# Graph transformer on one core: the edge-to-rank one-hot as one VectorE instruction per chunk

## What was changed

`place_edges` writes all 16 tiles of a chunk in one `tensor_tensor` of 128x2048, which is called once, behind the second quarter of scores. TensorE's wait for it counts one signal for each chunk in place of four. The values are the same.

```diff
-            def place_edges(dve, c, b, i, q):
+            def place_edges(dve, c, b, i):
                 dve.wait_ge(s_used[b], ONE + i)
-                dve.tensor_tensor(to_rank[:, b, q * QT:(q + 1) * QT], lane[:].unsqueeze(1).broadcast_to([P, QT, P]),
-                                  local_c[:, ds(c * CT + q * QT, QT)].unsqueeze(2).broadcast_to([P, QT, P]), ALU.is_equal
+                dve.tensor_tensor(to_rank[:, b], lane[:].unsqueeze(1).broadcast_to([P, CT, P]),
+                                  local_c[:, ds(c * CT, CT)].unsqueeze(2).broadcast_to([P, CT, P]), ALU.is_equal
                                   ).then_inc(s_to[b], 1)
...
-                for q in range(4):
-                    place_edges(dve, 0, 0, 0, q)
+                place_edges(dve, 0, 0, 0)
...
-                            if q in (1, 2):
-                                place_edges(dve, c + 1, 1 - b, i + b, 2 * q - 2)
-                                place_edges(dve, c + 1, 1 - b, i + b, 2 * q - 1)
+                            if q == 1:
+                                place_edges(dve, c + 1, 1 - b, i + b)
...
-                        pe.wait_ge(s_to[b], (i + 1) * 4)
+                        pe.wait_ge(s_to[b], i + 1)
```

## What the kernel has to compute

```python
def gt_layer(x, ntype, etype, src, dst, Wk, Wq, Wv, Wa, Watt, Wmsg, pri, skip, g, b):
    ...
    kw = kT[src, :, etype]
    m = vT[src, :, etype]
    a = jnp.einsum('ehd,ehd->eh', kw, q[dst]) * pri[:, etype].T / SQRT_D
    att = edge_softmax(a, dst, n)
    msg = (m * att[:, :, None]).reshape(-1, H * HS)
    hag = jax.ops.segment_sum(msg, dst, num_segments=n)
    ...
```

## The kernel as it stood

| | before |
|---|---|
| time, median of 3 runs | 6846.97 us (6843.81 to 6849.09) |
| profiled execution, its own time | 6849.88 us |
| its span | 6848.1 us |
| busy: PE, DVE, ACT, POOL | 3916.7, 3827.3, 1428.3, 3948.8 us |
| gathers of the edge stage (L912), busy | 3077.3 us, 3136 instructions |
| `to_rank` pieces (L961), busy | 509.2 us, 792 instructions |

### One profiled run, no edit

How to read it: one execution, slowest core, us unless ns; L and a number is a source line. 1 busy time by engine, 2 the same in 40 slices (tenths; PEclk the granted TensorE clock), 3 DMA queues, 4 the chain that set the end, 5 groups by cost and what they waited for, 6 DMA issues and landing times. The chain is left out here.

```text
span 6848.1 us, 80997 instructions
## 1 busy us (share of the span) xinstructions
PE 3916.7 (57%) x18423; PEld 2900.1 (42%) x18424; DVE 3827.3 (56%) x6446; ACT 1428.3 (21%) x3714; POOL 3948.8 (58%) x4007
## 2 busy tenths in 40 slices
PE   0107886666666666664307886666666666664311
PEld 0102223555555555553202223655555655653110
DVE  1315555666666666665385554666666666665373
ACT  0003442111111111112103443111111111112111
POOL 0454334777777777773304334777777777774305
PEclk9559998667667767666558998676766666776555
DMA  2214997676666777664104998666666666674101
GB/s 68 51 41 173 411 408 296 184 184 193 184 185 191 184 185 188 187 183 111 32 18 150 411 408 304 186 191 184 186 188 186 186 191 185 187 191 115 32 3 35
DMA packets 433241, 1228.51 MB, mean 179 GB/s; under 512 B 152983, under 2 KB 222570, under 8 KB 357425
## 3 DMA queue, kind: packets, MB, share of 16 engines
q0 software_dynamic: 223248, 853.51, 38.7%
q1 hardware_dynamic: 146097, 148.81, 12.0%
q10 hardware_dynamic: 63360, 221.74, 8.5%
HBM read 574.03 MB, written 649.66 MB: 179 GB/s over the span
## 5 line engine op out<-in xcount | busy, mean ns | idle before, releaser
L912 POOL DMA_INDIRECT kv_e<-table_d,row_s x3136 | 3077.3, 981 | 989.6 <-issue 982.0
L1081 PE MATMUL sum_ps<-pv,to_rank 128*128 128x136 f32 x6272 | 1228.5, 381 | 299.1 <-DVE pv L999 299.1
L1081 PEld LDWEIGHTS sum_ps<-pv,to_rank 128*128 128x128 f32 x6272 | 1190.0, 285 | 355.8 <-issue 355.8
L1047 PE MATMUL qe_ps<-q_w,of_rank 128*128 (+1 forms) x6336 | 1108.1, 333 | 389.2 <-DVE kq L978 312.2
L1047 PEld LDWEIGHTS qe_ps<-q_w,of_rank 128*128 128x128 f32 x6336 | 959.8, 233 | 514.1 <-issue 478.5
L978 DVE TENSOR_TENSOR kq<-kv_e,qe_ps 128x512 f32<-128x512 f32 x784 | 535.9, 684 | 1076.3 <-DMA kv_e<-table_d,row_s 1076.1
L808 PE MATMUL k_ps<-edge_w,kv_t 64*128 64x512 f32 x1568 | 809.8, 628 | 163.7 <-DVE piece L818 160.1
L808 PE MATMUL v_ps<-edge_w,kv_t 64*128 64x512 f32 x1568 | 808.3, 629 | 0.0
L818 DVE COPY piece<-k_ps 128x512 f32<-128x512 f32 x784 | 532.0, 689 | 444.2 <-SPq L779 305.8
L764 POOL DMA_INDIRECT table_d<-piece,t_row x392 | 373.8, 954 | 652.7 <-DVE piece L818 634.8
L1033 ACT COPY sums<-sum_ps 128x408 f32<-128x408 f32 (+1 forms) x1176 | 523.3, 462 | 1015.4 <-PE sum_ps L1081 1014.2
(11 more groups left out here) (268 smaller groups left out, 3320.7 us busy)
## 6 DMA issues: line engine op xcount, KB each, us to landing
part_d<-sums ACTq DMA_DIRECT2D x196, 1088.0 KB, 5.1
local_b<-local_d SPq DMA_DIRECT2D x200, 512.0 KB
kv_e<-table_d,row_s POOLq DMA_INDIRECT x3136, 2.8
q_w<-q_d SPq DMA_DIRECT2D x200, 64.0 KB
table_d<-piece,t_row POOLq DMA_INDIRECT x392, 7.8
flag<-start_d SPq DMA_DIRECT2D x392, 8.0 KB
q_d<-zero SPq DMA_DIRECT2D x50, 64.0 KB
max_d<-ends_max ACTq DMA_DIRECT2D x196, 1.0 KB, 4.4
```

The source lines that it names most:

```text
L912: pool.indirect_dma_start(out=kv_e[:, b, t, :], out_offset=None, in_=table_d, in_offset=bass.IndirectOffsetOnAxis(ap=row_s[:, b, t:t + 1], ...
L1047: last = pe.matmul(qe_ps[:, t * D:(t + 1) * D], of_rank[:, b, t, :], rows, start=True, stop=True)
L1081: last = pe.matmul(sum_ps[:, n % 3, (t - t0) * REC:(t - t0 + 1) * REC], to_rank[:, b, t, :], pv[:, b, t, :], start=True, stop=True)
```

## On the chip

New time over old: 1.0371, so slower.

| | before | after |
|---|---|---|
| time, median of 8 runs each | 6849.92 us (6843.81 to 6856.10) | 7104.77 us (7095.57 to 7110.91) |
| ratio of after to before, 95% interval | | 1.0371 (1.0360 to 1.0383) |
| profiled execution, span | 6848.1 us | 7101.6 us |
| gathers of the edge stage, busy | 3077.3 us | 3332.3 us |
| VectorE busy | 3827.3 us | 3777.7 us |

A forecast was written before the change was run, and what follows sets the result against it. The prediction took GpSimd's edge-stage gathers as the bound, 20.75 us a chunk, with VectorE a follower. The estimated 90 us of VectorE savings lay off the path, so the sum was 0: 6846 us, range 6838 to 6855.

The forecast's parts named there:

- paced by GpSimd's gathers: Edge stage: GpSimd issues gathers one after another, 1.297 us each, 4067 us over 196 chunks; VectorE follows.
- sum 0: Edge stage: VectorE's saved time lies off the path and becomes a longer wait for the gathers; no change, 6846 us.
- The other side: Edge-stage gathers: the long instruction holds overlapped ones, 0.26 us on two a chunk, 102 us, so 6949 us; slower 0.07.
- the argument against it: Edge stage: a gather that started under the present pieces, of the same operation and types, took 0.95 us.
- 2.25 was estimated: One-hot on VectorE: one 128x2048 instruction should take about 2.25 us where four pieces take 2.7.
- 90 was estimated: One-hot on VectorE: some 0.45 us saved a chunk, 90 us of VectorE time in all.
- The third quarter's product came later: Third quarter of scores: TensorE gets its product 0.9 us later, then waits for the fourth quarter's scores anyway.

## Looking back

### Why the prediction was wrong

**What set the time.** The prediction said that the edge stage is paced by GpSimd's gathers, at 1.297 us for each of 3136, and that VectorE follows. That was right: in every kernel tried the time moved as the gathers' busy time did, to within 2 us.

**The step that failed.** The prediction then went on to "sum 0", since no time of VectorE lies on that path. The pacing engine hardly waits for a signal of another engine (982.0 of its 989.6 us idle before the gathers are its own issue), but its instructions are held by what VectorE is executing. The main cause of the measured 254.9 us is this: while VectorE runs the one-hot with both inputs in SBUF, a gather that has started is held until that instruction ends, and needs 0.82 us more. One instruction of 2.28 us is longer than the 1.25 us from one gather to the next, so it caught one gather in every chunk, 198 for 198 instructions, and held it for 1.51 us on the mean; four pieces of about 0.65 us had lost 0.25 us a chunk. Over the span the holds under this one-hot grew from 48.6 to 299.2 us, by 250.6 us; those under the bf16 one-hot grew by 8.5 us, from 50.5 to 59.0, and the gathers were busy for 255.0 us longer. With the wide instruction left as long and where it was, but one of its inputs read from PSUM, the holds under it were gone and the kernel took 6785.70 us, against 6846.01 us for the kernel before. With four pieces in a row in the new place it took 6831.13 us, with two 6901.06.

**The other side was named, with a wrong size and a wrong dismissal.** The prediction gave the hold of an overlapped gather as the strongest way to a slower kernel, at 0.26 us on two gathers of each chunk, 102 us. The mechanism was right. The term was mis-sized: it was one gather a chunk and not two, and 1.51 us and not 0.26, since 0.26 us was read under pieces of the bf16 one-hot of 0.42 us each; the hold goes by what is left of the running instruction, so it had to grow with the instruction, to at most 3.08 - 0.95 = 2.13 us here. And the argument against it, one gather that took 0.95 us though it started under the present pieces, rested on a gather that started 0.03 us after the piece did (2510.71 and 2510.68). In the kernel after, gathers that start up to 0.027 us after the wide instruction take 0.95 us, and those from 0.029 us on take 3.08 us and less, the closer to its end the less: the edge lies where that gather started, so it had slipped through. A row of the kernel before one chunk later, 1.26 us for a gather under the second piece, showed the hold.

**What held, and one more size.** The wide instruction took 2.284 us where 2.25 was estimated. The saving on VectorE was 57.1 us where 90 was estimated: four pieces were counted at 684 ns each, but they overlap in a row, and two take 1.28 us, so that four took 509.2 / 198 = 2.57 us and not 2.7. The third quarter's product came later, and that did cost nothing. The totals of TensorE's waits, us in total, times, longest us, of the kernel before:

```profile
PE turn_ps_ L1067 <- DVE score L981: 720.9, 196, 7.5
PE qe_ps L1047 <- DVE kq L978: 312.2, 287, 6.1
```

and of the kernel after:

```profile
PE qe_ps L1045 <- DVE kq L977: 606.3, 331, 5.3
PE turn_ps_ L1065 <- DVE score L980: 604.9, 196, 6.7
```

The wait on `kq` is for the products of the first three quarters together; by the product that ended just before, the third quarter's share rose from 200.2 to 444.1 us. Part of this comes off the wait for the fourth quarter's scores. With four pieces in the new place the wait on `kq` rose too, to 484.9 us, and the kernel was no slower than before.

**The rule beside it.** The Trainium skill, page "SBUF — State Buffer", section "Who interferes with whom", says that a VectorE instruction with two SBUF inputs contends with a GpSimd instruction that reads SBUF; by the same page's section "SBUF: two separate sides", the one that starts first has the ports for the whole instruction, and the other is blocked. The trace agrees: the 198 held gathers end 0.82 or 0.83 us after the one-hot's end. The first of these sections reports a probe in which a tensor-tensor instruction did not stall a DMA; for this gather the measurement is otherwise, 2.46 us on the mean for the held ones against 0.95, and the measurement decides. Which access of the gather is held, for example that to its list of rows in SBUF, no run here shows.

### What to carry to other kernels

Where GpSimd's gathers set the pace, VectorE's long instructions with both inputs in SBUF are not free, however much VectorE idles and whatever the chain of waits says. Keep such instructions short, so that a gather gets in between two of them, as it nearly always did here, or put one input into PSUM, which took away the whole loss here and the smaller one that the kernel before had under the same one-hot (48.6 us). In the profile this loss shows as a longer mean of the held engine's own instructions and not as a wait, so sort those by what the other engine was executing when they started, over many of them.

### What the hardware showed that was not expected

- Under the edge-to-rank one-hot, what happens in the first 0.13 us of a gather (0.95 - 0.82) decides: it either passes whole in 0.95 us or ends 0.82 us after the VectorE instruction. With the wide instruction the edge is sharp: a gather that started 0.027 us after the instruction's start passed, and one that started 0.029 us after it took 3.08 us.
- A row of VectorE instructions back to back nearly always lets a held gather in between two of them. With two halves of 1.2 us the gather that started 0.04 us into the first got through at the end of that half. But it need not: in the same kernel one gather was held over both halves, and in the kernel before two were held to the end of a row of four pieces, for 2.50 and 3.60 us in all. All three stand at the start of an edge stage, ahead of the loop over the chunks; what differs there was not tried. The one under the two halves:

```profile
4258.47 2.35 DVE L962 TENSOR_TENSOR to_rank<-lane,local_c 128x1024 f32<-128x1024 f32 x2
4258.58 3.06 POOL L912 DMA_INDIRECT kv_e<-table_d,row_s  x1 [0.31 <-issue]
```

- An input in PSUM costs the wide instruction no time: 2286 ns against 2284 with both inputs in SBUF. The copy that puts the ranks there took 0.17 us more a chunk.
- Under the bf16 one-hot, a tensor-scalar instruction with one tensor input, gathers take longer as well: 48.3 us over 239 gathers in the kernel with the PSUM input. Why, and what that costs in all, was not tried.
